# Splitting the turns of the first normalized tiles around the fourth tile of the token mixing

## The diff under test

The two halves of `xt` become two calls. The first half stays behind the third tile of the next batch; the second half goes behind the fourth. For batch 3, both stay where they were. Nothing changes on the other engines' lists.

```diff
-            def xt(b):
-                for p in range(PAIRS):
-                    pe.wait_ge(xn_ready, TT * b + PAIR * (p + 1))
-                    if b >= 1:
-                        pe.wait_ge(xnlo_ready, PAIRS * (b - 1) + p + 1)
-                    if b == B - 1 and p == 0:
-                        pe.wait_ge(m_raw, 1)
-                    turn(XT_BANKS[p], xn, p).then_inc(xt_done, 1)
+            def xt(b, p):
+                pe.wait_ge(xn_ready, TT * b + PAIR * (p + 1))
+                if b >= 1:
+                    pe.wait_ge(xnlo_ready, PAIRS * (b - 1) + p + 1)
+                if b == B - 1 and p == 0:
+                    pe.wait_ge(m_raw, 1)
+                turn(XT_BANKS[p], xn, p).then_inc(xt_done, 1)
...
                 tok_mix(b, 0)
                 tok_mix(b, 1)
                 tok_mix(b, 2)
-                xt(b - 1)
+                xt(b - 1, 0)
                 tok_mix(b, 3)
+                xt(b - 1, 1)
             dft_m()
             for j in range(TT):
                 qkv(0, j)
-            xt(B - 1)
+            xt(B - 1, 0)
+            xt(B - 1, 1)
             qkv(0, 4)
             qkv(0, 5)
```

## The computation

```python
h = einsum('bhid,oi,od->bho', x, weighted_sum, weight)        # token mixing
h = h + attention_and_mlp(layernorm(h))                       # rmsnorm, q/k/v, linear attention with
                                                              # exp(-t*t/2), proj, rmsnorm, conv1, gelu, conv2
h = h + real(ifft(fft(layernorm(h)) @ w)) + bias              # spectral layer
```

## The kernel as it stood

| what | value |
| --- | --- |
| median of 3 runs (lowest, highest) | 188.83 us (187.82, 189.67) |
| the profiled execution: its time, its span | 188.69 us, 187.0 us |
| granted TensorE clock, mean | 1.0 |
| busy: TensorE, VectorE, ScalarE, GpSimd | 97%, 76%, 61%, 18% |
| TensorE's share of the chain that ended last | 81% |
| TensorE's waits in total: for constants; for the DMA of the spectral weights; for `xn`; for `xn_lo` of L1239 | 1.1; 1.0; 0.3; 0.2 us |
| turns start, batches 0, 1, 2, 3 | 29.43, 42.22, 53.98, 65.05 us |
| first matmul after the turns of batch 0, 1, 2 | 30.82, 43.01, 54.77 us |
| ScalarE writes `xn`, 4 tiles, batches 0, 1, 2 | 28.28, 39.64, 51.51 us, 2.08 us each time |
| GpSimd's root, batch 2 | from 48.21 us, 2.54 us |
| `dft_m` starts | 57.68 us |

### One profiled run, no edit

How to read it: one execution, slowest core, us unless ns; L and a number is a source line. 1 busy time by engine, 2 the same in 40 slices (tenths; PEclk the granted TensorE clock), 3 DMA queues, 4 the chain that set the end, 5 groups by cost and what they waited for, 6 DMA issues and landing times.

```text
span 187.0 us, 3490 instructions
## 1 busy us (share of the span) xinstructions
PE 181.5 (97%) x1346; PEld 171.1 (92%) x1346; DVE 141.4 (76%) x278; ACT 114.0 (61%) x224; POOL 32.8 (18%) x36
## 2 busy tenths in 40 slices
PE   7799999999999999999999999999999999999994
PEld 7699998999999898989988999888998999999993
DVE  0479765969698555983981996999884995898994
ACT  4096649967472895672387378999796633622220
POOL 3344050140611200000002000201130200020571
DMA  5986869737200000000000000000000001101106
GB/s 186 342 307 230 307 225 390 257 123 245 96 0 4 0 0 0 4 0 0 0 4 0 0 0 4 4 0 0 4 0 0 4 0 56 56 4 51 61 5 224
DMA packets 5200, 14.91 MB, mean 80 GB/s; under 512 B 704, under 2 KB 960, under 8 KB 5184
## 3 DMA queue, kind: packets, MB, share of 16 engines
q1 hardware_dynamic: 5184, 14.69, 22.1%
HBM read 12.59 MB, written 2.10 MB: 79 GB/s over the span
## 4 chain that ended last, share of the span: by engine, by line
PE 81%; DMA 6%; DVE 5%; ACT 2%; POOL 1%; SPq 1%; issue 1%
PE ps L290 18%; PE ps L291 18%; PE ps L292 18%; PE ps L348 7%; PE ps L433 4%; PE ps L429 4%; PE ps L431 4%; DMA x_ring<-lead 4%; PE ps L455 4%; DMA x_ring<-x 2%; DVE xlo_ring L1055 2%; PE ps L494 2%; POOL r L966 1%; SPq L250 1%; PE ps L405 1%; ACT xhi_ring L659 1%
## 5 line engine op out<-in xcount | busy, mean ns | idle before, releaser
L659 ACT ACTIVATE xhi_ring<-x_ring 128x512 fp32r<-128x512 f32 (+1 forms) x36 | 27.2, 770 | 6.0 <-DMA x_ring<-lead 3.6
L290 PE MATMUL ps<-wtok_hi,xhi_ring 128*128 128x256 f32 x96 | 26.9, 281 | 0.0
L292 PE MATMUL ps<-wtok_lo,xhi_ring 128*128 128x256 f32 x96 | 26.7, 278 | 0.0
L291 PE MATMUL ps<-wtok_hi,xlo_ring 128*128 128x256 f32 x96 | 26.7, 278 | 0.0
L659 ACT ACTIVATE xn_hi<-ps 128x512 fp32r<-128x512 f32 x24 | 13.1, 594 | 11.7 <-PE ps L348 11.7
L796 ACT ACTIVATE x_ring<-ps,vecs 128x512 f32<-128x512 f32 x16 | 11.0, 685 | 14.2 <-PE ps L292 14.0
L290 PEld LDWEIGHTS ps<-wtok_hi,xhi_ring 128*128 128x128 f32 x96 | 18.0, 188 | 0.0
L292 PEld LDWEIGHTS ps<-wtok_lo,xhi_ring 128*128 128x128 f32 x96 | 18.0, 188 | 0.0
L291 PEld LDWEIGHTS ps<-wtok_hi,xlo_ring 128*128 128x128 f32 x96 | 18.0, 188 | 0.0
L290 PE MATMUL ps<-c_hi,xhi_ring 128*128 128x256 f32 x64 | 18.0, 281 | 0.0
L291 PE MATMUL ps<-c_hi,xlo_ring 128*128 128x256 f32 x64 | 17.8, 278 | 0.0
(11 more groups left out here) (144 smaller groups left out, 543.9 us busy)
## 6 DMA issues: line engine op xcount, KB each, us to landing
x_ring<-x SPq DMA_DIRECT2D x12, 512.0 KB, 4.2
out<-h SPq DMA_DIRECT2D x7, 256.0 KB, 2.0
x_ring<-lead SPq DMA_DIRECT2D x3, 512.0 KB, 7.5
wtok<-conv_w SPq DMA_DIRECT2D x2, 512.0 KB, 4.4
wtok<-qkv_w SPq DMA_DIRECT2D x1, 768.0 KB, 5.4
x_ring<-lead SPq DMA_DIRECT2D x2, 256.0 KB, 4.5
k<-lead SPq DMA_DIRECT2D x1, 512.0 KB, 5.4
x_ring<-chan SPq DMA_DIRECT2D x1, 512.0 KB, 3.7
```

Source lines behind the costliest of these rows:

```text
L290: nc.tensor.matmul(bank_ap, w_hi, m_hi_, start=first, stop=False)
L291: nc.tensor.matmul(bank_ap, w_lo, m_hi_, start=False, stop=False)
L292: return nc.tensor.matmul(bank_ap, w_hi, m_lo_, start=False, stop=last)
L659: nc.scalar.activation(dst, src, ACT.Copy).then_inc(done, 1)
```

## Forecast, written ahead of the run

TensorE was taken as the bound where the change acts: 0.58 us saved less 0.15 us for switches, about 0.45 us early, but dft_m waits and starts 0.5 us later: 188.8 + 0.5 = 189.3 us, range 188.2 to 190.2 us.

## On the chip

Run time stayed within half a per cent, up by 0.47%.

The changed kernel takes 189.72 us (median of 20 runs, 189.06 to 190.56) against 188.88 us for the kernel before (20 runs, 187.80 to 189.67). The ratio is 1.0047, with a 95% interval of 1.0029 to 1.0065: slower by 0.55 to 1.23 us, 0.9 us in the middle. The profiled execution took 189.43 us with a span of 187.6 us (188.69 and 187.0 before); the mean granted clock is 1.0 in both.

What follows compares the result with a forecast made beforehand.

Steps and rivals of the forecast that it cites:

- the late second half would hold up the statistics: Batch 1's second transposes start near 45.0 us instead of 42.6; batch 2's statistics on VectorE, behind the second xn_lo, move 0.6 us.
- The size of that delay: Second xn_lo of batch 1 on VectorE runs from about 46.2 to 46.85 us, against 46.26 before; statistics move by 0.6 us.
- dft_m would wait, and the time would go up by 0.5 us: On TensorE, dft_m waits about 1 us for batch 2's first xn_lo and starts near 58.2 us, 0.5 us later.
- the saving of 0.58 us at the turns of batch 0: 24 matmuls (2.9 us) cover TensorE's wait for ScalarE's third and fourth normalized tiles, taking 0.58 us off the path.
- The slack at dft_m: 0.15 us at dft_m; if VectorE's chain moves by less, part of the 0.45 us stays and the kernel takes 188.5 us.
- three more switches cost 0.15 us: Three more changes between transposes and matmuls on TensorE cost an estimated 0.05 us each, 0.15 us.
- nothing behind dft_m would absorb the delay: Behind dft_m TensorE has almost no wait that could absorb the 0.5 us.
- a gain at batch 0 would be waited away at dft_m: TensorE's early arrival of about 0.45 us at dft_m is turned into a wait of about 1 us there.

## Afterwards

### Why the prediction was right in its direction and short in its size

**Main cause.** The change made the kernel 0.9 us slower (ratio 1.0047, 1.0029 to 1.0065) because TensorE's `dft_m`, the 16 matmuls behind the token mixing, now waits for VectorE. Putting batch 1's second four transposes behind the fourth mixed tile of batch 2 makes them start at 45.01 us. ScalarE and VectorE go through their lists in order, and they hold the copies of the mixed tiles and the statistics of batch 2 behind that half, so VectorE stood idle for 0.74 us, the statistics moved by 0.71 us (46.18 to 46.89), the shifts by 0.71 us, and the first `xn_lo` of batch 2 by 0.72 us. `dft_m` writes into the bank that this `xn_lo` reads, and it stood idle for 0.60 us until that was made. With the wait taken away by another bank the changed kernel came to a ratio of 1.0014 (0.9984 to 1.0044), where the same bank in the kernel before gave 1.0017. With the delay taken away by letting the other two engines' order follow the split it came to 1.0008 (0.9991 to 1.0026). With the turns of batch 1 alone split, the whole loss was there, 1.0051 (1.0025 to 1.0076).

**That the late second half would hold up the statistics: right.** The prediction put the second half at 45.0 us and the second `xn_lo` at 46.2 us; they came at 45.01 and 46.28. The Trainium skill, page "PSUM — Partial Sum Buffer", section "Engine vs sequencer instructions", says that the queues of ScalarE, VectorE and GpSimdE are strict first in, first out. The trace agrees: TensorE had made the first two mixed tiles of batch 2 before it turned to batch 1's first half at 41.75 us, but ScalarE stood idle for 1.67 us until the second half was turned, copied that at 45.65, and the mixed tiles only at 46.14. VectorE likewise took the statistics at 46.89, right behind the late `xn_lo`.

**The size of that delay: 0.6 us forecast, 0.71 measured.** The forecast had the second `xn_lo` end at 46.85 us, and it ended at 46.97 (46.28 + 0.69), where the pair had ended at 46.26 before. It started 0.08 us later and took 0.04 us longer than forecast.

**That dft_m would wait, and the time would go up by 0.5 us: right in direction, 0.9 us measured.** In the two traces that the forecast compares, `dft_m` moved from 57.68 to 58.40, so by 0.72 us, where 0.5 was predicted. It was held back by 0.71 to 0.76 us where a wait of about 1 us was predicted. That the 0.72 us lie so near the measured loss is in part luck, because the two executions also differ in their first turns (29.43 and 29.66 us) and in the spacing of their matmuls.

**The step that failed: the saving of 0.58 us at the turns of batch 0, of which 0.45 us was to reach dft_m as an early arrival.** The gap was real in the one execution that was read, and belonged to it. There TensorE had mixed the three tiles ahead of the turns with a matmul every 113.4 ns and came at 29.43 us, and ScalarE ended the fourth normalized tile 0.93 us later (28.28 + 2.08 = 30.36). In a second trace of the same kernel the matmuls came every 117.9 ns, the turns began at 30.86 us, the fourth tile was there 0.35 us later, and all eight transposes ran together. In the trace of the changed kernel it was there 0.36 us behind the first turns (27.94 + 2.08 = 30.02, and 29.66), so nothing was to be saved there either. Where the split stood without the wait (with the other engines' order following it, and with another bank for `dft_m`), `dft_m` started 28.11 and 28.16 us behind the first turns, and in the second trace of the kernel before 28.09: TensorE came no earlier with the change.

The size of the loss hangs on this. Against the second trace, which has no gap, `dft_m` is 0.65 us later with the change (28.74 - 28.09), and 0.74 us later with the turns of batch 1 alone split (28.83 - 28.09). Against the first it is 0.49 us (28.74 - 28.25), close to the forecast of 0.5, as both count the gap to the kernel before. But the first trace also has a stage of 96 matmuls that is 0.42 us shorter (10.97 against 11.39 us, between the turns of batches 1 and 2), so this closeness is luck too. The 0.65 to 0.74 us lie inside the measured 0.55 to 1.23 us; where in it the true loss lies, the runs can't tell.

**The slack at dft_m: 0.15 us forecast, nothing in the trace that was read, 0.42 us in the second.** The 0.15 us were the distance from the end of the first `xn_lo` of batch 2 to the start of `dft_m`. In the changed kernel, where `dft_m` waited for it, the distance is 0.15 us as well (58.25 to 58.40), so it is the time of the release and no slack. In the second trace of the kernel before it is 0.57 us, and 0.42 of these are slack. Against the first turns that `xn_lo` ended at 27.52 us in the second trace (58.38 - 30.86) and at 28.59 us with the change (58.25 - 29.66), 1.07 us later: slack took 0.42 of that, and the other 0.65 us reached `dft_m`.

**That three more switches cost 0.15 us: too high.** No row stood behind the 0.05 us for each. With the split and no wait `dft_m` started 28.11 and 28.16 us behind the first turns, without the split 28.08 and 28.09: 0.02 to 0.08 us for all three.

**That nothing behind dft_m would absorb the delay: right.** From its start to the end of the span were 129.2 to 129.3 us in all eight traces.

**That a gain at batch 0 would be waited away at dft_m: not shown.** With the turns of batch 0 alone split the ratio was 0.9987 (0.9963 to 1.0011), and `dft_m` had no wait.

### What to carry to other kernels

Moving an instruction later on one engine also moves everything that stands behind its consumers in the other engines' lists; before such a move, follow each of these lists to the next thing that the moved engine will wait for, and let the consumers' order follow the move. Here that gave the loss back, and no gain beyond it could be measured. A gap of half a microsecond that one trace shows may come from how that execution happened to be timed: look at a second trace before counting it as a saving. To compare two traces, count from a point just ahead of the changed code, since what came before it differed here by up to 1.7 us, and compare the stages in between one by one, since one of them differed by 0.42 us between two traces of one kernel.

### What the runs showed of the hardware

The mixing matmuls (256 columns, one weight load each) ran at one of two spacings, which changed between stages and between executions of one kernel, at a granted clock of 1.00 throughout. The timeline of PE in the first trace of the kernel before, where the first and the fourth start are 0.34 us apart:

```profile
22.39 0.28 PE L291 MATMUL ps<-wtok_hi,xlo_ring 128*128 128x256 f32 x1
22.50 0.28 PE L292 MATMUL ps<-wtok_lo,xhi_ring 128*128 128x256 f32 x1
22.61 0.28 PE L290 MATMUL ps<-wtok_hi,xhi_ring 128*128 128x256 f32 x1
22.73 0.28 PE L291 MATMUL ps<-wtok_hi,xlo_ring 128*128 128x256 f32 x1
```

and in the second trace of the same kernel, where they are 0.35 us apart:

```profile
22.50 0.28 PE L291 MATMUL ps<-wtok_hi,xlo_ring 128*128 128x256 f32 x1
22.62 0.28 PE L292 MATMUL ps<-wtok_lo,xhi_ring 128*128 128x256 f32 x1
22.73 0.28 PE L290 MATMUL ps<-wtok_hi,xhi_ring 128*128 128x256 f32 x1
22.85 0.28 PE L291 MATMUL ps<-wtok_hi,xlo_ring 128*128 128x256 f32 x1
```

Over the 71 spacings of that stage the means are 113.4 and 117.9 ns, and a stage keeps its spacing until the next turns. Four and a half nanoseconds are 0.32 us over the 71 spacings here, and the stage of 96 matmuls between the turns of batches 1 and 2 took 10.97 us in the first trace and 11.39 us in the second, 0.42 us more: not far from the 0.65 to 0.74 us of the effect studied. The Trainium skill, page "TensorE: Matmul & The Clock Gate", section "Wait — 56ns, not 53.3ns?", gives N / 2.4 GHz + 2.5 ns from start to start of back-to-back matmuls of N columns at the high clock level, which would be an estimated 109.2 ns for 256 columns; both spacings measured here are longer, and the measurement decides. What sets which of the two comes was not found.
